# Routed sublayers: a tile count for each scatter and gather, gathers in another order, first sums three tiles later

## The chip, the cores and the metric

The kernel runs on one core of one Trainium2 chip. Its engines work side by side, each through a list of instructions of its own, and meet at semaphores: TensorE (PE, matmuls), VectorE (DVE), ScalarE (ACT), GpSimd (POOL) and SyncE (SP, which issues most DMAs). The metric is the device time of one execution; of the kernel before, three were timed: 3501.96, 3505.65 and 3505.97 us, with a median of 3505.65 us.

## The reference, cut to what matters

A decoder of four layers, three sublayers each, every one followed by a residual sum and a layer norm, on 128 x 64 = 8192 tokens of 128 numbers. The change touches the first sublayer (`moe_first`) and the last (`moe_last`). Both send each token to experts out of eight, two in the first and one in the last:

```python
logits = x @ gate_w + gate_b                      # first: top 2 of 8 experts
probs = jax.nn.softmax(logits, axis=1)
topw, topi = jax.lax.top_k(probs, K)
topw = topw / topw.sum(axis=-1, keepdims=True)
hid = jax.nn.gelu(jnp.einsum('nd,edf->enf', x, w1) + b1[:, None, :])
out = jnp.einsum('enf,efd->end', hid, w2) + b2[:, None, :]
...
buf = jnp.zeros((E * capacity + 1, D), dtype=x.dtype).at[slot].set(xf)   # last: top 1 with a capacity
h = jax.nn.gelu(jnp.einsum('ecd,edf->ecf', eb, W1) + b1[:, None, :], approximate=False)
y = jnp.einsum('ecf,efd->ecd', h, W2) + b2[:, None, :]
gathered = yf[jnp.minimum(slot, E * capacity - 1)]
out_flat = jnp.where(valid[:, None], gathered, 0.0) * combine_w[:, None]
```

Then x becomes the layer norm of x plus that output.

## The kernel before, in words

Both sublayers are built by `moe` (L665). The 64 tiles of 128 tokens are cut into three parts of 16, 32 and 16 tiles. For each part VectorE finds every token's slot, so that the tokens of one expert lie together in DRAM (`slot_x`), padded to slot tiles of 256 rows. GpSimd scatters the tokens there: one indirect DMA per tile of tokens and choice (`scatter`). The slot tiles of all parts then run through one long loop over j: SP loads the expert's weights and the tile's rows; TensorE turns the rows (`turn`), multiplies by the first matrix (`hidden`), ScalarE applies the gelu, TensorE multiplies by the second (`output`, two banks in turn), VectorE evicts the result (`evict`, L936, which counts `out_done` up), SP stores it to `slot_y`.

When all slot tiles of a part are stored, its tokens can be gathered back: per chunk of four token tiles, GpSimd issues one indirect DMA for each tile and choice (`gather`, L794), so eight a chunk in `moe_first` and four in `moe_last`, into one of two buffers `token_y`. VectorE sums the chunk with its residual and takes the moments (`combine`, L779, L581, L585), GpSimd makes the inverse standard deviation (`inverse_std`, L593, L595), VectorE normalises (L627).

What sets the order: each engine runs its list in order. On VectorE chunk c's `combine` stands right behind the eviction of slot tile `due(c)` and its normalisation behind the next eviction. While the tiles of part 1 run, the four chunks of part 0 are combined and part 2 is scattered; while those of part 2 run, the eight chunks of part 1 are combined. The last four chunks come after the loop in `moe_last`, and within the next sublayer in `moe_first` (`hand_over`).

Slot tiles per part are 23, 39 and 23 in `moe_first`, 15, 23 and 15 in `moe_last`; `reach` holds their running sums (0, 23, 62, 85 and 0, 15, 38, 53). So part 1's eight chunks are due at tiles 65, 67, 69, 72, 74, 76, 79, 81 of 85, and 41, 42, 43, 45, 46, 47, 49, 50 of 53.

On GpSimd `finish_chunk(c)` issues the gather of chunk c if it is its part's first, then that of chunk c+1 and then c's inverse standard deviation. Every second scatter waits for a count of evictions:

```python
if part and n % 2 == 0 and n:
    pool.wait_ge(out_done, reach[part - 1] + n * (NTS[part - 1] - 6) // pairs)
```

## Time and profile before

| what | value |
|---|---|
| median of three timed runs | 3505.65 us |
| profiled execution, its own time | 3499.41 us |
| span of the profiled execution | 3497.7 us |
| TensorE matmuls, busy | 2816.4 us, 81% of the span |
| VectorE, busy | 2183.7 us, 62% |
| ScalarE, busy | 1828.1 us, 52% |
| GpSimd, busy | 1834.9 us, 52% |
| `moe_first`, first to last eviction | 90.3 to 463.8 us |
| `moe_last`, first to last eviction | 3235.2 to 3456.3 us |

The span is the time from the first to the last recorded instruction; 1.7 us of the execution's own time lie around it. A busy share is an average over twelve sublayers with different limits, so it doesn't say what bounds a routed sublayer: for that the waits and timelines of its own stretch are read.

### The profile page before, as it was taken

How to read it: one execution, taken by the hardware profiler on the slowest of the kernel's cores; microseconds unless marked ns; L12 is line 12 of the kernel's file. 1: busy time of each engine (PE TensorE's matmuls, PEld its weight loads, DVE VectorE, ACT ScalarE, POOL GpSimd, SP SyncE). 2: the span in 40 equal slices, each digit the busy share in tenths (PEclk: the TensorE clock that was granted, in tenths of full speed). 3: DMA queues.
4: the chain of work that ended last, by engine and by line, in shares of the span. 5: the costliest groups of instructions: out<-in, count | busy, mean ns of one | idle time of the engine just before them, and what ended most of it. 6: DMA issues, size and time to landing. Idle time of an engine off the chain costs nothing. (4 is left out here: it accounts for less than half of the span.)

```text
span 3497.7 us, 83528 instructions
## 1 busy us (share of the span) xinstructions
PE 2816.4 (81%) x28622; PEld 1994.6 (57%) x28638; DVE 2183.7 (62%) x5986; ACT 1828.1 (52%) x3516; POOL 1834.9 (52%) x1742
## 2 busy tenths in 40 slices
PE   2989878978888699935449997996988769996994
PEld 2888755755555466613336664664444436665884
DVE  3022347568888488861458886777899767885124
ACT  0445347445555466601236665775466766762442
POOL 4652755347776554434665555664043755553436
PEclk9999988999998799955569998998999889996997
DMA  9877730201010212116511112221000012222774
GB/s 322 236 235 223 210 88 25 8 20 38 38 47 31 75 62 75 55 49 179 143 37 56 51 53 93 83 87 57 1 1 1 5 28 63 73 69 83 240 234 136
DMA packets 325163, 315.44 MB, mean 90 GB/s; under 512 B 111350, under 2 KB 244889, under 8 KB 324508
## 3 DMA queue, kind: packets, MB, share of 16 engines
q1 hardware_dynamic: 283244, 261.98, 24.8%
q0 software_dynamic: 16384, 33.59, 3.2%
q10 hardware_dynamic: 25264, 16.40, 1.6%
q8 instruction: 153, 2.51, 0.3%
q14 instruction: 118, 0.97, 0.1%
HBM read 167.28 MB, written 60.69 MB: 65 GB/s over the span
## 5 line engine op out<-in xcount | busy, mean ns | idle before, releaser
L936 DVE TENSOR_TENSOR moe_first_tile_y<-moe_first_out_ps,moe_first_expert_w 128x256 f32<-128x256 f32 x85 | 35.9, 422 | 277.1 <-PE moe_first_out_ps L1067 277.0
L1056 PE MATMUL moe_first_hid_ps<-moe_first_tile_xT,moe_first_expert_w 128*128 128x256 f32 x680 | 167.6, 391 | 14.2 <-ACT moe_first_hid L1118 14.2
L1870 POOL TENSOR_TENSOR causal_k_blocks<-causal_k_T,headmask 128x1024 f32<-128x1024 f32 x64 | 121.3, 1897 | 99.6 <-PE causal_scores L1480 94.0
L1870 POOL TENSOR_TENSOR alibi_k_blocks<-alibi_k_T,headmask 128x1024 f32<-128x1024 f32 x64 | 121.2, 1896 | 94.1 <-PE alibi_scores L1480 90.1
L1067 PEld LDWEIGHTS moe_first_out_ps<-moe_first_expert_w,moe_first_hid 128*128 128x128 f32 x1360 | 166.7, 193 | 6.1 <-issue 1.3
L794 POOL DMA_INDIRECT moe_first_token_y<-slot_y,moe_first_slots x128 | 124.3, 971 | 84.7 <-issue 64.7
L1067 PE MATMUL moe_first_out_ps<-moe_first_expert_w,moe_first_hid 128*128 128x128 f32 x1360 | 166.9, 276 | 1.1 <-ACT moe_first_hid L1118 1.1
L1137 POOL DMA_INDIRECT slot_x<-x_tok,moe_first_slots x128 | 124.9, 976 | 81.3 <-issue 37.4
L1870 POOL TENSOR_TENSOR full_k_blocks<-full_k_T,headmask 128x1024 f32<-128x1024 f32 x64 | 120.7, 1896 | 84.6 <-PE full_scores L1480 79.6
L1118 ACT ACTIVATE moe_first_hid<-moe_first_hid_ps,moe_first_expert_w 128x256 f32<-128x256 f32 x340 | 138.7, 471 | 41.6 <-PE moe_first_hid_ps L1056 41.5
L3163 PE MATMUL L_ffn_experts<-weights_odd,x_T 128*128 128x512 f32 x256 | 143.0, 642 | 12.4 <-ACT L_ffn_expert_out L3263 11.3
L1870 POOL TENSOR_TENSOR keys_k_blocks<-keys_k_T,headmask 128x1024 f32<-128x1024 f32 x64 | 120.9, 1899 | 45.7 <-PE keys_scores L1480 42.0
L1056 PEld LDWEIGHTS moe_first_hid_ps<-moe_first_tile_xT,moe_first_expert_w 128*128 128x128 f32 x680 | 126.3, 196 | 30.9 <-issue 16.5
L3086 DVE SCALAR_TENSOR_TENSOR L_ffn_combined<-L_ffn_expert_out,L_ffn_mix,L_ffn_combined 128x128 f32<-128x128 f32 x448 | 139.1, 373 | 4.0
L1870 POOL TENSOR_TENSOR diff_k_blocks<-diff_k_T,headmask 128x1024 f32<-128x1024 f32 x64 | 121.7, 1912 | 10.9 <-POOL diff_k_T L1857 5.9
L936 DVE TENSOR_TENSOR moe_last_tile_y<-moe_last_out_ps,moe_last_expert_w 128x256 f32<-128x256 f32 x53 | 22.5, 424 | 157.2 <-PE moe_last_out_ps L1067 157.2
L1727 DVE TENSOR_REDUCE keys_maxima<-keys_scores 128x8 f32<-128x512 f32 x128 | 87.8, 686 | 49.4 <-PE keys_scores L1480 48.5
L1624 ACT ACTIVATE diff_probs_T<-diff_pT 128x512 f32<-128x512 f32 x128 | 76.1, 595 | 79.6 <-PE diff_pT L1494 79.1
L1727 DVE TENSOR_REDUCE causal_maxima<-causal_scores 128x8 f32<-128x512 f32 x128 | 87.7, 686 | 45.8 <-PE causal_scores L1480 44.9
L1727 DVE TENSOR_REDUCE diff_maxima<-diff_scores 128x8 f32<-128x512 f32 x128 | 87.2, 681 | 46.5 <-PE diff_scores L1480 46.5
L1727 DVE TENSOR_REDUCE full_maxima<-full_scores 128x8 f32<-128x512 f32 x128 | 87.7, 685 | 45.2 <-PE full_scores L1480 44.2
L1727 DVE TENSOR_REDUCE alibi_maxima<-alibi_scores 128x8 f32<-128x512 f32 x128 | 87.7, 685 | 42.3 <-PE alibi_scores L1480 41.8
(568 smaller groups left out, 8805.8 us busy)
## 6 DMA issues: line engine op xcount, KB each, us to landing
moe_first_expert_w<-in_L_attn_experts SPq DMA_DIRECT2D x85, 578.0 KB
moe_last_expert_w<-in_L_ffn_experts SPq DMA_DIRECT2D x53, 578.0 KB
moe_first_tile_x<-slot_x SPq DMA_DIRECT2D x85, 128.0 KB
slot_y<-moe_first_tile_y SPq DMA_DIRECT2D x85, 128.0 KB
slot_x<-blank ACTq DMA_DIRECT2D x2, 4992.0 KB, 40.2
L_ffn_tile_x<-slot_x SPq DMA_DIRECT2D x32, 256.0 KB
slot_y<-L_ffn_tile_y SPq DMA_DIRECT2D x32, 256.0 KB
moe_last_tile_x<-slot_x SPq DMA_DIRECT2D x53, 128.0 KB
```

The costliest lines, as they stand in the source:

```text
L794: pool.indirect_dma_start(y_in[:, p, k, r, :], None, slot_y[part][0:NTS[part] * SLOT_TILE, :], bass.IndirectOffsetOnAxis(slots[:, part, r, ...
L936: dve.tensor_tensor(y_out[:, q, :, :], out_bank[q][:, 0:SLOT_TILE].rearrange("p (s d) -> p s d", s=SPAN), over(wall[:, j % RING, 2 * FF + ...
L1056: last = pe.matmul(hid_bank[h][:, SLOT_TILE * (b % 2):SLOT_TILE * (b % 2) + SLOT_TILE], wall[:, j % RING, 128 * b:128 * b + 128], xT[:, j ...
L1067: last = pe.matmul(out_bank[j % 2][:, D * s:D * s + D], hid[:, j % 2, b, TILE * s:TILE * s + TILE], wall[:, j % RING, FF + D * b:FF + D * ...
L1118: act.activation(hid[:, j % 2, b, :], hid_bank[b // 2][:, SLOT_TILE * (b % 2):SLOT_TILE * (b % 2) + SLOT_TILE], gelu, bias=wall[:, j % RIN ...
L1137: pool.indirect_dma_start(slot_x[part][:, :], bass.IndirectOffsetOnAxis(slots[:, part, r, t:t + 1], 0), net.x_tok[:, origin[part] + t, :], ...
L1624: act.activation(probs_T[:, t.p, 4 * g:4 * g + 4, :].rearrange("p k t -> p (k t)"), pT_bank[:, :], ACT.Copy)\
L1727: dve.tensor_reduce(maxima[:, t.p, heads], src, AX_X, ALU.max).then_inc(max_done, 1)
L1870: pool.tensor_tensor(k_blocks[:, t.p, :, :], keys.to_broadcast([128, 8, TILE]), lanes.to_broadcast([128, 8, TILE]), ALU.mult).then_inc(spr ...
L3086: last = dve.scalar_tensor_tensor(combined[:, p, k, :], expert_out[:, p, k, e, :], w, combined[:, p, k, :], ALU.mult, ALU.add)
L3163: pe.matmul(expert_bank[g][:, :], net.x_T[:, TILE * t:TILE * t + TILE], experts_s[:, 4 * g:4 * g + 4, :].rearrange("p e d -> p (e d)"), st ...
```

## The change

It has four parts, all in `moe`. Chunk sums of part 0 come later: `due` starts 6 tiles after the part's end and no longer 3 (tiles 29, 37, 45, 53 where it was 26, 34, 43, 52 in `moe_first`; 21, 25, 29, 33 where it was 18, 22, 27, 32 in `moe_last`). Each scatter of part 1, not every second, waits for a count of evictions, one tile more than before. Each gather of part 0 and 1 has a count of its own (`pace`), and in part 0 it is preceded by one scatter of part 2 (eight a chunk in `moe_first`, four in `moe_last`). And the gather of a chunk stands after the inverse standard deviation of the chunk before it. The last four chunks are left as they were.

```diff
-            return reach[part + 1] + 3 + chunks[part].index(c) * (NTS[part + 1] - 4) // len(chunks[part])
+            settle = 6 if part == 0 else 3
+            return reach[part + 1] + settle + chunks[part].index(c) * (NTS[part + 1] - settle - 1) // len(chunks[part])
...
-        def gather(pool, c, some):
+        def gather(pool, c, some, pace=None):
...
+                    if pace is not None:
+                        pace(k * top + r)
...
-                        if part and n % 2 == 0 and n:
-                            pool.wait_ge(out_done, reach[part - 1] + n * (NTS[part - 1] - 6) // pairs)
+                        if part == 1 and n:
+                            pool.wait_ge(out_done, 1 + n * (NTS[0] - 6) // (top * sizes[1]))
...
-                def finish_chunk(c):
-                    if c == chunks[part_of[c]][0]:
-                        gather(pool, c, range(PER))
-                    if c + 1 < CHUNKS and part_of[c + 1] == part_of[c]:
-                        gather(pool, c + 1, range(PER))
-                    tail.inverse_std(pool, c)
+                def gather_paced(c, scatters):
+
+                    if c and part_of[c] == part_of[c - 1]:
+                        begin, end = due(c - 1) + 1, due(c) - 1
+                    else:
+                        begin, end = reach[part_of[c] + 1], due(c) - 1
+
+                    def pace(i):
+                        pool.wait_ge(out_done, begin + i * (end - begin) // ROWS)
+                        scatter(2, scatters[len(scatters) * i // ROWS:len(scatters) * (i + 1) // ROWS])
+
+                    gather(pool, c, range(PER), pace)
...
+                share = top * sizes[2] // len(chunks[0])
+                for c in range(last_chunks[0]):
+                    gather_paced(c, range(share * c, share * (c + 1)) if part_of[c] == 0 else range(0))
+                    tail.inverse_std(pool, c)
```

The order on GpSimd in `moe_first`, where part 2's last scatter of before stands ahead of part 1's first gathers (a DMA of `token_y` is a gather, one of `slot_x` a scatter; a count behind a row stands for so many alike). Before:

```order
L1137 DMA slot_x<-x_tok,moe_first_slots 9984x128
L794 DMA moe_first_token_y<-slot_y,moe_first_slots 128x128 [waits moe_first_resid_summed,moe_first_slot_y_stored_odd,moe_first_slot_y_stored_even]
L794 DMA moe_first_token_y<-slot_y,moe_first_slots 128x128 x7
L794 DMA moe_first_token_y<-slot_y,moe_first_slots 128x128 [waits moe_first_resid_summed]
L794 DMA moe_first_token_y<-slot_y,moe_first_slots 128x128 x7
L593 TENSOR_SCALAR moe_first_ln_var_eps<-moe_first_ln_moments 128x4 [waits moe_first_ln_rstd_done,moe_first_ln_moments_done]
```

The same place on GpSimd now, from the last scatter of part 2 on:

```order
L1140 DMA slot_x<-x_tok,moe_first_slots 9984x128 [waits moe_first_out_done]
L797 DMA moe_first_token_y<-slot_y,moe_first_slots 128x128
L593 TENSOR_SCALAR moe_first_ln_var_eps<-moe_first_ln_moments 128x4 [waits moe_first_ln_rstd_done,moe_first_ln_moments_done]
L595 TENSOR_TENSOR moe_first_ln_rstd<-moe_first_ln_var_eps,minus_half 128x4 [waits moe_first_ln_var_eps_done]
L797 DMA moe_first_token_y<-slot_y,moe_first_slots 128x128 [waits moe_first_resid_summed,moe_first_out_done,moe_first_slot_y_stored_odd,moe_first_slot_y_stored_even]
L797 DMA moe_first_token_y<-slot_y,moe_first_slots 128x128 [waits moe_first_out_done] x7
L593 TENSOR_SCALAR moe_first_ln_var_eps<-moe_first_ln_moments 128x4 [waits moe_first_ln_rstd_done,moe_first_ln_moments_done]
```

Sixteen gathers stood ahead of chunk 4's inverse standard deviation, now there are eight; the eight of chunk 5 have moved behind it, and so it goes on to chunk 11.

The order on VectorE in `moe_first`, from the first eviction (L936) to the second chunk's sum. Before:

```order
L936 TENSOR_TENSOR moe_first_tile_y<-moe_first_out_ps,moe_first_expert_w 128x256 x27
L779 SCALAR_TENSOR_TENSOR moe_first_resid_sum<-moe_first_token_y,moe_first_weights,x_tok 128x128 x4
L779 SCALAR_TENSOR_TENSOR moe_first_resid_sum<-moe_first_token_y,moe_first_weights,moe_first_resid_sum 128x128 x4
L581 BN_STATS moe_first_ln_stats<-moe_first_resid_sum 128x6 x4
L585 BN_AGGR moe_first_ln_moments<-moe_first_ln_stats 128x2 x4
```

The same place on VectorE now, up to the first sum:

```order
L939 TENSOR_TENSOR moe_first_tile_y<-moe_first_out_ps,moe_first_expert_w 128x256 x30
L780 SCALAR_TENSOR_TENSOR moe_first_resid_sum<-moe_first_token_y,moe_first_weights,x_tok 128x128 x4
L780 SCALAR_TENSOR_TENSOR moe_first_resid_sum<-moe_first_token_y,moe_first_weights,moe_first_resid_sum 128x128 x4
L581 BN_STATS moe_first_ln_stats<-moe_first_resid_sum 128x6 x4
L585 BN_AGGR moe_first_ln_moments<-moe_first_ln_stats 128x2 x4
```

Thirty evictions stand ahead of the first sum where there were 27; within part 1 and after it VectorE's order is the same as before.

## Rows read from the trace of the kernel before

**Rows 1.** Waits of TensorE, 85:360 and 3235:3406: us in total, times, longest.

```profile
PE moe_first_turn_ps L1045 <- DMA moe_first_tile_x<-slot_x: 14.4, 20, 2.6
...
PE moe_last_turn_ps L1045 <- DMA moe_last_tile_x<-slot_x: 11.8, 17, 2.2
```

**Rows 2.** Waits of VectorE, 360:464 and 3405:3457, same columns.

```profile
DVE moe_first_tile_y L936 <- PE moe_first_out_ps L1067: 38.0, 12, 7.6
DVE x_tok L627 <- POOL moe_first_ln_rstd L595: 18.4, 7, 3.9
...
DVE moe_last_resid_sum L779 <- DMA moe_last_token_y<-slot_y,moe_last_slots: 5.4, 3, 2.5
```

**Rows 3.** Timeline of VectorE in `moe_first`: start, length, instruction, idle before it.

```profile
198.48 0.42 DVE L936 TENSOR_TENSOR moe_first_tile_y<-moe_first_out_ps,moe_first_expert_w 128x256 f32<-128x256 f32 x1 [3.69 <-PE moe_first_out_ps L1067]
199.35 1.14 DVE L779 SCALAR_TENSOR_TENSOR moe_first_resid_sum<-moe_first_token_y,moe_first_weights,x_tok 128x128 f32<-128x128 f32 x4 [0.44 <-DMA moe_first_token_y<-slot_y,moe_first_slots]
...
207.79 1.12 DVE L627 TENSOR_SCALAR x_tok<-moe_first_resid_sum,moe_first_ln_moments,moe_first_ln_rstd 128x128 f32<-128x128 f32 x4 [4.33 <-POOL moe_first_ln_rstd L595]
...
241.60 1.11 DVE L627 TENSOR_SCALAR x_tok<-moe_first_resid_sum,moe_first_ln_moments,moe_first_ln_rstd 128x128 f32<-128x128 f32 x4 [1.19 <-POOL moe_first_ln_rstd L595]
...
347.69 0.42 DVE L936 TENSOR_TENSOR moe_first_tile_y<-moe_first_out_ps,moe_first_expert_w 128x256 f32<-128x256 f32 x1 [3.31 <-PE moe_first_out_ps L1067]
...
366.46 1.14 DVE L779 SCALAR_TENSOR_TENSOR moe_first_resid_sum<-moe_first_token_y,moe_first_weights,x_tok 128x128 f32<-128x128 f32 x4 [2.39 <-issue]
...
443.48 1.13 DVE L779 SCALAR_TENSOR_TENSOR moe_first_resid_sum<-moe_first_token_y,moe_first_weights,x_tok 128x128 f32<-128x128 f32 x4
...
450.96 1.13 DVE L779 SCALAR_TENSOR_TENSOR moe_first_resid_sum<-moe_first_token_y,moe_first_weights,x_tok 128x128 f32<-128x128 f32 x4
...
463.78 0.43 DVE L936 TENSOR_TENSOR moe_first_tile_y<-moe_first_out_ps,moe_first_expert_w 128x256 f32<-128x256 f32 x1 [3.54 <-PE moe_first_out_ps L1067]
```

**Rows 4.** Timeline of GpSimd in `moe_first`.

```profile
165.42 0.96 POOL L1137 DMA_INDIRECT slot_x<-x_tok,moe_first_slots  x1 [0.30 <-issue]
186.34 0.98 POOL L794 DMA_INDIRECT moe_first_token_y<-slot_y,moe_first_slots  x1 [19.96 <-DMA slot_y<-moe_first_tile_y]
...
195.13 0.94 POOL L794 DMA_INDIRECT moe_first_token_y<-slot_y,moe_first_slots  x1 [0.30 <-issue]
...
360.94 0.95 POOL L794 DMA_INDIRECT moe_first_token_y<-slot_y,moe_first_slots  x1 [0.30 <-issue]
...
371.93 0.25 POOL L593 TENSOR_SCALAR moe_first_ln_var_eps<-moe_first_ln_moments 128x4 f32<-128x4 f32 x1
...
373.50 1.15 POOL L794 DMA_INDIRECT moe_first_token_y<-slot_y,moe_first_slots  x1 [0.19 <-issue]
...
382.46 0.94 POOL L794 DMA_INDIRECT moe_first_token_y<-slot_y,moe_first_slots  x1 [0.30 <-issue]
...
447.20 0.23 POOL L593 TENSOR_SCALAR moe_first_ln_var_eps<-moe_first_ln_moments 128x4 f32<-128x4 f32 x1 [3.01 <-DVE moe_first_ln_moments L585]
```

**Rows 5.** Timeline of VectorE in `moe_last`, sums of chunks 4, 6 and 11.

```profile
3405.85 1.13 DVE L779 SCALAR_TENSOR_TENSOR moe_last_resid_sum<-moe_last_token_y,moe_last_weights,x_tok 128x128 f32<-128x128 f32 x4
...
3417.32 1.14 DVE L779 SCALAR_TENSOR_TENSOR moe_last_resid_sum<-moe_last_token_y,moe_last_weights,x_tok 128x128 f32<-128x128 f32 x4 [2.45 <-DMA moe_last_token_y<-slot_y,moe_last_slots]
...
3451.33 1.13 DVE L779 SCALAR_TENSOR_TENSOR moe_last_resid_sum<-moe_last_token_y,moe_last_weights,x_tok 128x128 f32<-128x128 f32 x4
```

**Rows 6.** Timeline of GpSimd in `moe_last`.

```profile
3408.39 0.23 POOL L593 TENSOR_SCALAR moe_last_ln_var_eps<-moe_last_ln_moments 128x4 f32<-128x4 f32 x1 [4.45 <-DVE moe_last_ln_moments L585]
...
3409.95 1.09 POOL L794 DMA_INDIRECT moe_last_token_y<-slot_y,moe_last_slots  x1 [0.19 <-issue]
...
3413.86 0.96 POOL L794 DMA_INDIRECT moe_last_token_y<-slot_y,moe_last_slots  x1 [0.30 <-issue]
```

**Rows 7.** Busy times by window: PE, PEld, DVE, ACT, POOL, PEclk, DMA, GB/s.

```profile
432.00:438.00 6.00, 2.79 (x23) 2.37 (x22) 1.45 (x5) 1.79 (x5) 5.04 (x6) 1.00 0.74 204
438.00:444.00 6.00, 6.00 (x30) 5.36 (x29) 0.86 (x3) 2.60 (x7) 4.52 (x5) 0.72 0.54 157
```

More of the change, by code:

```diff
@@ L1129, in _ @@
             def _(pool):
+                ROWS = PER * top
                 def scatter(part, some):
-                    pairs = top * sizes[part]
                     for n in some:
                         t, r = divmod(n, top)
-                        if part and n % 2 == 0 and n:
-                            pool.wait_ge(out_done, reach[part - 1] + n * (NTS[part - 1] - 6) // pairs)
+                        if part == 1 and n:
+                            pool.wait_ge(out_done, 1 + n * (NTS[0] - 6) // (top * sizes[1]))
                         pool.indirect_dma_start(slot_x[part][:, :],
@@ L1139, in scatter @@
                                                 net.x_tok[:, origin[part] + t, :], None).then_inc(scattered[part], 16)
-                def finish_chunk(c):
-                    if c == chunks[part_of[c]][0]:
-                        gather(pool, c, range(PER))
-                    if c + 1 < CHUNKS and part_of[c + 1] == part_of[c]:
-                        gather(pool, c + 1, range(PER))
-                    tail.inverse_std(pool, c)
-                for part in range(parts):
+                def gather_paced(c, scatters):
[7 more added lines that the diff above has]
+                    gather(pool, c, range(PER), pace)
+                for part in range(2):
                     pool.wait_ge(net.cleared[part], 16)
@@ L1151, in _ @@
                     pool.wait_ge(planned, 2 * part + 2)
-                    pairs = top * sizes[part]
-                    if part < 2:
-                        scatter(part, range(pairs))
-                        continue
-                    turns = len(chunks[part - 2])
-                    for n, c in enumerate(chunks[part - 2]):
-                        finish_chunk(c)
-                        scatter(part, range(pairs * n // turns, pairs * (n + 1) // turns))
-                for some in chunks[max(parts - 2, 0):]:
-                    for c in some:
-                        if not hand_over or c not in last_chunks:
-                            finish_chunk(c)
+                    scatter(part, range(top * sizes[part]))
+                pool.wait_ge(net.cleared[2], 16)
+                net.await_rows(pool, 2)
+                pool.wait_ge(planned, 6)
+                share = top * sizes[2] // len(chunks[0])
+                for c in range(last_chunks[0]):
+                    gather_paced(c, range(share * c, share * (c + 1)) if part_of[c] == 0 else range(0))
+                    tail.inverse_std(pool, c)
+                if not hand_over:
+                    gather(pool, last_chunks[0], range(PER))
+                    for c in last_chunks:
+                        if c + 1 < CHUNKS:
+                            gather(pool, c + 1, range(PER))
+                        tail.inverse_std(pool, c)
         if not hand_over:
```

## The prediction

> **What bounds the kernel now.** I read the page's slices first: both routed sublayers keep TensorE nearly full and the DMA engines mostly busy, so either could set the pace there. Then the waits. Up to the end of part 1's tiles TensorE waits mostly for the load of a tile's rows, 14.4 us in `moe_first` and 11.8 us in `moe_last` [rows 1]. In the last third the picture turns: there VectorE waits 38.0 us for TensorE's outputs and 18.4 us for GpSimd's inverse standard deviation, and in `moe_last` 5.4 us for gathered rows [rows 2]. The timelines of VectorE and GpSimd say why. A tile that nothing holds takes 0.42 + 3.31 = 3.73 us (the eviction at 347.69 us) [rows 3]. Over the eight chunks of part 1, sum to sum, VectorE needs (450.96 - 366.46) / 7 = 12.07 us per chunk [rows 3], though `due` puts 16 tiles into 7 gaps, 8.53 us a gap. The reader is to see in GpSimd's rows that this is its own length of a chunk: from one inverse standard deviation (371.93) over eight gathers (373.50 to 382.46 + 0.94 = 383.40) it goes straight to the next [rows 4]. So in this stretch GpSimd already sets the pace, with the gather of chunk c+1 running while VectorE sums chunk c.
>
> **The change, part by part.**
>
> *Gather order in part 1 (the main term).* Before, `finish_chunk` issues the gather of chunk c+1 and then the inverse standard deviation of chunk c; afterwards gather c+1 stands behind the inverse standard deviation of c. That one waits for c's moments, so it waits for c's sum, so for c's gather. Gather and sum no longer overlap, although two buffers are there. Behind the waiting instruction on GpSimd stand the next gathers; VectorE waits for these in `combine`; behind that stand the evictions; and TensorE, two output banks ahead, waits for them. The cycle of one chunk is then a sum of four links. For `moe_first`:
> - sum to the inverse standard deviation's start: 447.20 - 443.48 = 3.72 us [rows 3, 4];
> - from there to the first gather: 373.50 - 371.93 = 1.57 us [rows 4];
> - eight gathers: 383.40 - 373.50 = 9.90 us [rows 4];
> - from the last gather's end to the sum it lets go: 199.35 - (195.13 + 0.94) = 3.28 us for chunk 0, 366.46 - (360.94 + 0.95) = 4.57 us for chunk 4 [rows 3, 4]; `moe_last` shows 3417.32 - (3413.86 + 0.96) = 2.50 us [rows 5, 6]. I take 3.28, the middle one; 2.50 and 4.57 are the ends.
>
> That is 18.47 us (17.69 to 19.76), seven times 129.3 us (123.8 to 138.3), against 450.96 - 366.46 = 84.5 us before [rows 3]: +44.8 us (+39.3 to +53.8). The new tile counts in this part hold nothing: for a gap of two tiles `begin` and `end` are both the count that `combine(c-1)` has already passed. Two or three tiles need 7.5 or 11.2 us and lie inside the 14.75 us of the last three links, so TensorE's work is covered; if it were not, that is a rival below.
>
> No landing in these rows is under 2.50 us [rows 5, 6]. The Trainium skill's "DMA: Bandwidth & Descriptors", section "Anatomy of one DMA — SWDGE (gpsimd) path", puts a DMA of GpSimd at a fixed 2.0 us, mostly the receipt of the write, and its bytes over 436 GB/s; for a gather's 64 KB that is an estimate of 2.15 us, and by it the two chains would be 7 x 1.13 + 7 x 0.35 = 10.4 us shorter than I make them, 3566 us in all. The measured landings are longer, with the DMA engines this busy, and decide.
>
> For `moe_last`, four gathers a chunk: 3408.39 - 3405.85 = 2.54, then 3409.95 - 3408.39 = 1.56, then 3413.86 + 0.96 - 3409.95 = 4.87, and a landing of 2.50 us: 11.47 us [rows 5, 6]. Seven times 80.3 us, against 3451.33 - 3405.85 = 45.5 us before [rows 5]: +34.8 us. With 4.57 us of landing it is +49.3 us; its own landing is the nearest row, and I take it.
>
> *After the last of these sums.* In `moe_first` the last eviction follows the sum by 463.78 - 450.96 = 12.8 us [rows 3]. In the new order TensorE has two outputs ready by then; the links 3.72 + 1.57, the normalisation (1.12 [rows 3]) and one tile of 3.73 remain, 10.1 us: -2.7 us (0 to -3.8). In `moe_last` nothing is moved there: 0.
>
> *First sums three tiles later, chunk 0 of `moe_first`.* Before, chunk 0's inverse standard deviation stands behind sixteen gathers, and VectorE waits 4.33 us at 207.79; chunk 1's, not so queued, 1.19 us at 241.60 [rows 3]. The difference, 3.1 us, goes. What may be late next is the gather itself, now with eight scatters between its rows: from 186.34 [rows 4], sixteen at 1.26 us, plus 3.28, is 209.8 us; the new tile comes at 198.48 + 3 x 3.73 = 209.7 us [rows 3]. So nothing is left over. I take -3.1 us (0 to -4.3). In `moe_last` neither wait was there. Nobody reads these sums before the next sublayer.
>
> *Scatters with a count each.* Part 1's scatters stand 0.96 + 0.30 = 1.26 us apart to the last at 165.42 us [rows 4], and the formula asks for one per 17/64 of a tile, 0.99 us: GpSimd's own pace is the slower, the added counts hold nothing after the first. They do hold scatters 1 to 3 behind the first eviction, so the last starts 3 x 1.26 = 3.8 us later, at 169.2 us; the first gather starts at 186.34, so that is covered. SP's first load of part 1's rows waits for their landing, some 3 us later than before at worst, for a tile that TensorE turns three tiles later. Only part 2's 48 scatters are truly spread. All that pacing can take away is TensorE's waiting for tile loads, 14.4 + 11.8 = 26.2 us [rows 1]. Against that stands 3.8 us of loss, were the three late scatters to crowd later loads. A third of the 144 scatters is spread and still issued in pairs, so I take -3 us, nearer to zero.
>
> Sum: 44.8 - 2.7 - 3.1 + 34.8 - 3 = +70.8 us. The profiled execution took 3499.41 us (span 3497.7 and 1.7 around it), which makes 3570.2; the median of the runs shown is 6.24 us above that execution, so 3505.65 + 70.8 = 3576.4 us. With all low ends, 39.3 - 3.8 - 4.3 + 34.8 - 26.2 = +39.8 us, 3545 us; with all high ends, 53.8 + 49.3 + 3.8 = +106.9 us, 3613 us.
>
> **The rivals.**
>
> *TensorE's clock takes over the chain.* In the window 432 to 438 us TensorE is busy for 2.79 of 6 us, and in the next the granted clock is 0.72 [rows 7], a mixture of 2.4 and 1.2 GHz. The new cycle leaves TensorE idle for longer in every chunk. If it stayed at 1.2 GHz, a tile would take 7.46 us: three tiles 22.4 against 18.47 us (twice in `moe_first`), two tiles 14.9 against 11.47 us (twice in `moe_last`), in sum 7.8 + 6.9 = +14.7 us: 3591 us. Against it: two tiles are already done when the sum begins, and that mostly hides the excess. "TensorE: Matmul & The Clock Gate", section "HAM oscillation — how this bites in real kernels", of the Trainium skill warns of just this: waits between bursts of matmuls bring back the throttled clock every time. The row agrees that the clock falls there.
>
> *Faster: early transfers were the bound.* The place is the load of each tile's rows while scatters and gathers share the DMA engines. If even spacing takes away all 26.2 us, and the 4.3 and 2.7 us go too, and part 1's gathers come early enough to cost nothing, the time is 3505.65 - 33 = 3472 us. It decides once the new chain lengthens a cycle by less than 33 / 14 = 2.4 us; the rows give 18.47 - 12.07 = 6.4 and 11.47 - 45.5 / 7 = 5.0 us. Even with a landing of nothing it would be 3.1 and 2.5 us.
>
> *The change doesn't do what it says.* None of the paced counts hold anything beyond the first few, and scatters stay as dense as before. Then the terms of -3 and -3.1 us fall away and 3583 us remain; the order of the gathers alone sets the time.
>
> *Half of the chain is covered.* If the wait in `moe_first` is mostly time in which VectorE was idle anyway (38.0 + 18.4 = 56.4 us there [rows 2]), only `moe_last`'s +34.8 us stays: 3540 us. Against it: that idle time is already inside the 84.5 us that I subtract.
>
> **How the numbers follow.** Forecast 0.66 (own range 3545 to 3600), clock 0.10, inert pacing 0.08, half covered 0.07, faster 0.06, and 0.03 that gains and losses meet. The likeliest gives 3576 us. The range reaches from half covered to the high end less what is improbable, 3538 to 3608 us, with some 0.15 outside. A measurement of this kernel tells 0.2%, some 7 us, from no change: slower has 0.91, the same 0.03, faster 0.06.
>
> **What would show it.** Right: in part 1 of both sublayers GpSimd's gathers begin some 0.2 us after each inverse standard deviation and not before; sums stand 17.7 to 19.8 and 11.5 to 13.5 us apart; VectorE's wait before `combine` names the gather's DMA, in all seven cycles; TensorE's waits for the output bank grow there, and nowhere else. Chunk 0's 4.33 us shrink to some 1.2 us. TensorE's waits for tile loads stay above 20 us. Wrong: sums in part 1 at 12 and 6.5 us, or a shortening before 350 us of more than 26 us.

## The result, and the profile after

The changed kernel takes 3560.16 us (median of 8 runs, 3555.23 to 3568.04), the kernel before in the same comparison 3503.53 us. The ratio is 1.0166, with an interval of 1.0153 to 1.0179: 56.6 us slower. The forecast was 3576 us, of which 2.1 us are the different medians of the kernel before (3505.65 and 3503.53).

The page after begins with these rows: the span, busy time by engine, and 40 equal slices of the span with TensorE's granted clock and the DMA engines' busy share, both in tenths (9 is 90% or more).

```profile
span 3573.4 us, 83549 instructions
...
PE 2835.7 (79%) x28622; PEld 2008.7 (56%) x28638; DVE 2184.6 (61%) x5986; ACT 1830.3 (51%) x3516; POOL 1837.6 (51%) x1742
...
PEclk9999878999899699965569998997999889996996
DMA  9877531200101111116511112221000012214762
```

VectorE, ScalarE and GpSimd are busy for as long as before, to 3 us; TensorE's busy time is 19.3 us longer at a lower granted clock (0.893 of full speed on average, 0.900 before). Most of the added time is idle time. The profiled execution (3575.10 us) was longer than all eight timed ones, so its sum is not the timed difference. What can be read from it is where the time lies. VectorE's evictions mark the stages: the first tile, the first that part 1's chunks fall into, and the last, of `moe_first` and then of `moe_last`.

```profile
89.94 0.42 DVE L939 TENSOR_TENSOR moe_first_tile_y<-moe_first_out_ps,moe_first_expert_w 128x256 f32<-128x256 f32 x1 [23.68 <-PE moe_first_out_ps L1070]
...
367.50 0.42 DVE L939 TENSOR_TENSOR moe_first_tile_y<-moe_first_out_ps,moe_first_expert_w 128x256 f32<-128x256 f32 x1 [4.34 <-PE moe_first_out_ps L1070]
...
501.24 0.42 DVE L939 TENSOR_TENSOR moe_first_tile_y<-moe_first_out_ps,moe_first_expert_w 128x256 f32<-128x256 f32 x1 [5.77 <-PE moe_first_out_ps L1070]
...
3277.87 0.42 DVE L939 TENSOR_TENSOR moe_last_tile_y<-moe_last_out_ps,moe_last_expert_w 128x256 f32<-128x256 f32 x1 [9.62 <-PE moe_last_out_ps L1070]
...
3447.11 0.43 DVE L939 TENSOR_TENSOR moe_last_tile_y<-moe_last_out_ps,moe_last_expert_w 128x256 f32<-128x256 f32 x1 [3.43 <-PE moe_last_out_ps L1070]
...
3532.04 0.42 DVE L939 TENSOR_TENSOR moe_last_tile_y<-moe_last_out_ps,moe_last_expert_w 128x256 f32<-128x256 f32 x1
```

The differences of these rows, and of the same tiles' rows in the other profiles, make the table on which the rest of this document draws (us, one profiled execution each; tiles counted from 0):

| kernel | `moe_first` tiles 0 to 65 | tiles 65 to 84 | `moe_last` tiles 0 to 41 | tiles 41 to 52 | between the two |
|---|---|---|---|---|---|
| before | 273.4 | 100.1 | 170.3 | 50.8 | 2771.4 |
| after | 277.6 | 133.7 | 169.2 | 84.9 | 2776.6 |
| e1, order only | 271.9 | 132.8 | 168.6 | 83.5 | 2772.1 |
| e2, gathers ahead again | 276.1 | 96.1 | 167.6 | 48.7 | 2775.2 |
| e3, ahead in `moe_first` only | 274.2 | 99.7 | 171.8 | 85.1 | 2776.5 |
| e4, no tile counts | 269.6 | 131.3 | 167.2 | 83.5 | 2771.1 |
| e5, one tile of four ahead | 278.2 | 118.1 | 170.4 | 80.5 | 2770.1 |
| e6, later sums only | 272.5 | 97.4 | 175.8 | 49.9 | 2774.4 |
| e7, counts and interleaving only | 285.8 | 98.6 | 170.7 | 50.7 | 2769.2 |
| e8, extra loads | 283.8 | 150.3 | 170.6 | 83.9 | 2777.8 |
| e9, ahead, no counts | 270.6 | 97.4 | 167.9 | 49.5 | 2771.1 |
| e10, ahead, one chunk more handed on | 274.2 | 94.1 | 169.4 | 48.4 | 2786.5 |
| e11, as e10, no counts | 269.4 | 89.5 | 169.3 | 51.8 | 2798.6 |

The two stages of part 1's sums (columns two and four) grew by 33.6 and 34.1 us. The other columns scatter between kernels that do not differ there: the last one runs from 2769.2 to 2777.8 us without e10 and e11, which differ in it. So a few microseconds in one of these columns are not an effect.

The waits of VectorE in those two stages, first 366 to 502 and then 3450 to 3533 us (total, times, longest):

```profile
DVE moe_first_resid_sum L780 <- DMA moe_first_token_y<-slot_y,moe_first_slots: 56.0, 8, 11.1
DVE moe_first_tile_y L939 <- PE moe_first_out_ps L1070: 27.8, 4, 9.0
DVE x_tok L627 <- POOL moe_first_ln_rstd L595: 9.5, 8, 1.2
...
DVE moe_last_resid_sum L780 <- DMA moe_last_token_y<-slot_y,moe_last_slots: 51.4, 7, 9.5
```

Before, VectorE's waits there were for TensorE's outputs and for the inverse standard deviation [rows 2]. Now each sum waits for its gather. One whole cycle on GpSimd and VectorE, in that order, shows the four links:

```profile
372.90 0.23 POOL L593 TENSOR_SCALAR moe_first_ln_var_eps<-moe_first_ln_moments 128x4 f32<-128x4 f32 x1 [7.28 <-DVE moe_first_ln_moments L585]
373.21 1.04 POOL L595 TENSOR_TENSOR moe_first_ln_rstd<-moe_first_ln_var_eps,minus_half 128x4 f32<-128x4 f32 x1
374.44 1.16 POOL L797 DMA_INDIRECT moe_first_token_y<-slot_y,moe_first_slots  x1 [0.19 <-issue]
...
383.43 0.95 POOL L797 DMA_INDIRECT moe_first_token_y<-slot_y,moe_first_slots  x1 [0.30 <-issue]
389.69 0.23 POOL L593 TENSOR_SCALAR moe_first_ln_var_eps<-moe_first_ln_moments 128x4 f32<-128x4 f32 x1 [5.31 <-DVE moe_first_ln_moments L585]
...
369.17 1.14 DVE L780 SCALAR_TENSOR_TENSOR moe_first_resid_sum<-moe_first_token_y,moe_first_weights,x_tok 128x128 f32<-128x128 f32 x4 [1.24 <-DMA moe_first_token_y<-slot_y,moe_first_slots]
...
385.96 1.14 DVE L780 SCALAR_TENSOR_TENSOR moe_first_resid_sum<-moe_first_token_y,moe_first_weights,x_tok 128x128 f32<-128x128 f32 x4 [9.82 <-DMA moe_first_token_y<-slot_y,moe_first_slots]
```

Sum to inverse standard deviation 372.90 - 369.17 = 3.73 us; to the first gather 1.54; eight gathers to 383.43 + 0.95 = 384.38, 9.94; landing (from the last gather's end on GpSimd to the sum that it lets go) 385.96 - 384.38 = 1.58. The reader is to see 0.19 us between the inverse standard deviation and the first gather behind it, and 5.31 and 7.28 us in which GpSimd stands still; in [rows 4] it went from the one to the other without a gap.

### The profile page after: what moved, and what is told of

Read it like the earlier page. It is cut to its first block and busy times, and to the rows that moved or that the text cites. A ratio compares the mean times of both kernels' runs of the same rounds, so it can differ in the third digit from the quotient of the medians.

```text
span 3573.4 us, 83549 instructions
## 1 busy us (share of the span) xinstructions
PE 2835.7 (79%) x28622; PEld 2008.7 (56%) x28638; DVE 2184.6 (61%) x5986; ACT 1830.3 (51%) x3516; POOL 1837.6 (51%) x1742
## 5 line engine op out<-in xcount | busy, mean ns | idle before, releaser
L797 POOL DMA_INDIRECT moe_first_token_y<-slot_y,moe_first_slots x128 | 125.0, 977 | 73.2 <-issue 70.8
L1738 DVE TENSOR_REDUCE causal_maxima<-causal_scores 128x8 f32<-128x512 f32 x128 | 87.8, 686 | 45.8 <-PE causal_scores L1491 44.8
```

The source lines that it names most:

```text
L797: pool.indirect_dma_start(y_in[:, p, k, r, :], None, slot_y[part][0:NTS[part] * SLOT_TILE, :], bass.IndirectOffsetOnAxis(slots[:, part, r, ...
L1738: dve.tensor_reduce(maxima[:, t.p, heads], src, AX_X, ALU.max).then_inc(max_done, 1)
```

## The experiments

Theory: the loss is the chain of four links in part 1, because gather c+1 stands behind the instruction of GpSimd that waits for sum c. Rivals: the tile counts hold GpSimd back; the granted clock falls and sets the time; the later or interleaved early work costs something.

### The gather order alone (e1)

The kernel before, with this in `finish_chunk`:

```diff
 def finish_chunk(c):
+    if part_of[c] == 1:
+        gather(pool, c, range(PER))
+        tail.inverse_std(pool, c)
+        return
```

> The kernel before, with one thing moved: in part 1 of both sublayers the gather of a chunk stands behind the inverse standard deviation of the chunk before it. Nothing else of the change. Chain theory (gather, landing, sum and inverse standard deviation follow one another): part 1's sums 16.5 to 18.5 us apart in moe_first and 10.5 to 12 in moe_last, and 50 to 70 us more than before. Rival (the early part, its scatters and the later first sums, makes the time): within 5 us of before, sums some 12 and 6.5 us apart.

Measured: 3565.1 us, ratio 1.018 (1.0163 to 1.0197), +62.7 us on a median of 3502.45. The two stages are 132.8 and 83.5 us, like the changed kernel's. The order in part 1 alone does all of the loss.

### Everything but the gather order (e2)

The changed kernel, with the loop over chunks so. Part 0 keeps the changed order:

```diff
-    gather_paced(c, range(share * c, share * (c + 1)) if part_of[c] == 0 else range(0))
+    if part_of[c] == 0:
+        gather_paced(c, range(share * c, share * (c + 1)) if part_of[c] == 0 else range(0))
+    else:
+        if c == chunks[1][0]:
+            gather(pool, c, range(PER))
+        if part_of[c + 1] == 1:
+            gather(pool, c + 1, range(PER))
     tail.inverse_std(pool, c)
```

> The changed kernel with one thing taken back: in part 1 of both sublayers the gather of chunk c+1 is issued before c's inverse standard deviation again (and waits for no count of its own). Chain theory: the loss goes nearly whole, 3498 to 3510 us, within 7 us of before; sums some 12 and 6.5 us apart. Rival (the early part): 45 us or more above before.

Measured: 3495.77 us, ratio 0.9977 (0.9967 to 0.9987): 6.7 us faster than the kernel before. Both stages of part 1 are back, at 96.1 and 48.7 us. This version is faster than both kernels. The two runs fit together: e1's +62.7 us less these 6.7 are 56.0, where 56.6 was measured for the whole change. In part 0 the changed order does little harm: the sums of e2 in `moe_first` stand 34 us apart there (212.97, 247.68, 281.95 and 316.20 us) and none waits for its gather; in `moe_last`, some 18 us apart, two wait, for 0.16 and 2.33 us.

### The order taken back in the first sublayer only (e3)

As e2, under the condition `part_of[c] == 0 or not hand_over`, which leaves `moe_last` with the changed order.

> As the run before it, but the gather order is taken back in moe_first alone; moe_last keeps the changed order. Chain theory: moe_last's seven longer cycles remain, 28 to 38 us more than before. A rival in which one sublayer hides its chain: within 7 us of before, or 50 us and more above it.

Measured: 3532.66 us, ratio 1.0078 (1.006 to 1.0095). So `moe_last`'s chain alone is 3532.66 - 3495.77 = 36.9 us over e2, and `moe_first`'s 3560.16 - 3532.66 = 27.5 us. That is 30.2 us over the kernel before, within the 28 to 38 expected. By the ratios, which take each run against the kernel before in its own comparison, the two chains are some 35 and 31 us, and the intervals leave 7 to 8 us in either, so that they differ is not shown. The two sublayers add up, and neither hides the other.

### No tile counts (e4)

The changed kernel without the waits of GpSimd for `out_done`:

```diff
-    if part == 1 and n:
-        pool.wait_ge(out_done, 1 + n * (NTS[0] - 6) // (top * sizes[1]))
...
-    pool.wait_ge(out_done, begin + i * (end - begin) // ROWS)
```

> The changed kernel without any of the tile counts that scatters and gathers of GpSimd wait for (they hold no data back); order of instructions as in the changed kernel. Chain theory, with the counts inert: 50 to 65 us more than before, within 6 us of the changed kernel. Rival (the counts spread the transfers and so win back part of the loss): 10 us or more above the changed kernel. Rival (the counts hold gathers back and cost the time): 20 us or more below it.

Measured: 3560.7 us, ratio 1.0171 (1.0154 to 1.0188), the changed kernel's own time. The counts do move something. These are the last scatter of part 1 in the changed kernel, and then in e4:

```profile
169.09 0.96 POOL L1140 DMA_INDIRECT slot_x<-x_tok,moe_first_slots  x1 [0.31 <-issue]
```

```profile
149.16 0.96 POOL L1138 DMA_INDIRECT slot_x<-x_tok,moe_first_slots  x1 [0.30 <-issue]
```

Before it was at 165.42 [rows 4]. The first load of part 1's rows waits for all these scatters. TensorE's waits from 160 to 190 us, of the changed kernel and of e4:

```profile
PE moe_first_turn_ps L1048 <- DMA moe_first_tile_x<-slot_x: 4.3, 3, 2.9
```

```profile
PE moe_first_turn_ps L1048 <- DMA moe_first_tile_x<-slot_x: 0.3, 1, 0.3
```

A loss of 4 us is there to be seen, and yet the medians are alike. Counts neither cause the loss nor are worth anything that these times can tell.

### One tile of four ahead (e5)

If the chain is right, issuing a quarter of the gathers ahead must take a quarter of their time out of the cycle (the lines for part 1):

```diff
...
+    if part_of[c + 1] == 1:
+        gather(pool, c + 1, range(1))
     tail.inverse_std(pool, c)
+    if part_of[c + 1] == 1:
+        gather(pool, c + 1, range(1, PER))
```

> The changed kernel, but in part 1 the gathers of one tile of the next chunk (of its four) are issued ahead of the inverse standard deviation of the chunk at hand, the other three behind it. The chain theory takes each link from the changed kernel's rows: the cycle loses the gathers issued ahead and nothing else, so in moe_first 17.1 us less 2 x 1.25 = 14.6 us per chunk, in moe_last 11.4 less 1.25 = 10.1 us; over seven cycles each 17.5 + 8.8 = 26 us less than the changed kernel's 3560: 3534 us (3526 to 3542). Rival, that any lead hides the whole wait: about 3496, as with all four tiles ahead. Rival, that the loss comes from when the gathers may begin and not from how many stand behind: 3560, spacing unchanged.

Measured: 3551.51 us, ratio 1.0138 (1.012 to 1.0157): 8.7 us less than the changed kernel, not 26. In `moe_first` the spacing is as told: first sums from 371.21 to 473.94 us, 102.7 / 7 = 14.7 us where 14.6 was expected, and that stage is 118.1 us instead of 131 to 134. In one of the seven cycles the sum (at 459.65 us) does not wait for a gather: the third tile's eviction comes last there, after 8.44 us of waiting for TensorE. In `moe_last` the sums go from 3427.10 to 3502.33, 10.75 us, where 10.1 was expected and 11.4 was measured without the lead. There the landings after the third tile's gather run from 1.6 to 5.2 us, so what the lead took off the gathers the landing partly gave back. That explains `moe_last`; it does not explain the time. The two stages together, 198.7 us, are 16 to 20 us shorter than in e1, e4 and the changed kernel, and the timed median only 8.7. By the ratios it is 9.8 us, and the two intervals together reach from some 2 to 18 us, so the stages' 16 may still fit and the expected 26 do not. The mechanism in `moe_first` is confirmed by the spacing; the size in time is not, and why it fell short stays open.

### Later sums only (e6), counts and interleaving only (e7)

e6 is the kernel before with `settle = 6` for part 0; e7 is e2 with `settle = 3`.

> The kernel before with one edit: the sums of part 0's chunks fall due six tiles after part 0's outputs, not three. If the 6.7 us that the changed kernel gained apart from the gather order are the first chunk's wait of 4.3 us on VectorE and the waits it drags along: 3496 to 3499 us. If they come from spreading gathers and scatters over tiles: 3502, as before.

> The change without its gather order of part 1 (gathers one chunk ahead) and with the first sums of part 0 three tiles after its outputs again: only the tile counts and the interleaving of gathers and scatters are left. If the later sums are the gain: 3502 us, as before, or a little above since with three tiles and paced gathers chunk 0's gathers end later. If the interleaving is the gain: about 3496.

Measured: e6 3506.16 us, ratio 1.0008 (0.9997 to 1.0019); e7 3508.36 us, ratio 1.0012 (1.0002 to 1.0023). Neither half alone is worth e2's 6.7 us. For e7 the trace says why. This is chunk 0's sum on VectorE in e7:

```profile
210.34 1.14 DVE L780 SCALAR_TENSOR_TENSOR moe_first_resid_sum<-moe_first_token_y,moe_first_weights,x_tok 128x128 f32<-128x128 f32 x4 [7.83 <-DMA moe_first_token_y<-slot_y,moe_first_slots]
```

With scatters between them the gathers of chunk 0 are late for a sum that falls due three tiles after part 0, and VectorE waits 7.83 us for them, against 0.44 us before [rows 3]. With six tiles the wait is gone. So interleaving needs the later sums. What the two give together beyond that is not located: e2's profile is shorter than that of the kernel before in part 1's stages (4.1 and 2.0 us), whose order is the same in both, and e6 and e7 are nearly as short there (97.4 and 98.6 in `moe_first`) without a gain in time.

### More traffic during the chain (e8)

The landing was the link with the widest bounds. Here the DMA engines get more to do in that stage, by two loads of 578 KB into spare buffers per tile (shortened):

```diff
+    if hand_over and j >= reach[2]:
+        for q in range(2):
+            if j > reach[2]:
+                sp.wait_ge(spare_landed[q], 16 * (j - reach[2]))
+            sp.dma_start(spare[:, q:q + 1, :]..., experts[q:q + 1, :, :]...).then_inc(spare_landed[q], 16)
```

> The changed kernel, with two extra loads of 578 KB from the experts' weights into spare buffers at each tile of moe_first's last part, which nothing reads. It asks whether the landing of the last gather of a chunk (1.6 to 2.8 us in the changed kernel, where the DMA engines stood at 0.48 of the time, 2.5 to 4.6 in the kernel before at 0.69) follows the load on the DMA engines. If it does: the busy share of that stage rises towards 0.8 or more, landings to 3 us and more, and the sums stand 18.5 us apart or more. If the landing has a length of its own: it stays at 1.6 us and the sums at 17.1 us, with the tiles' own loads late instead.

Measured: 3599.79 us, one run. The window 366 to 490 us of the changed kernel and then of e8 (length, busy time of PE, PEld, DVE, ACT and POOL, granted clock, DMA share, GB/s):

```profile
366.00:490.00 124.00, 87.69 (x508) 78.11 (x506) 39.71 (x161) 37.30 (x94) 63.46 (x70) 0.83 0.48 142
```

```profile
366.00:490.00 124.00, 82.21 (x431) 70.87 (x431) 33.58 (x135) 34.69 (x85) 54.18 (x60) 0.82 0.81 283
```

And one cycle of e8, the gathers of GpSimd and the sum of VectorE that they let go:

```profile
458.87 1.16 POOL L799 DMA_INDIRECT moe_first_token_y<-slot_y,moe_first_slots  x1 [0.19 <-issue]
...
467.83 0.94 POOL L799 DMA_INDIRECT moe_first_token_y<-slot_y,moe_first_slots  x1 [0.30 <-issue]
...
473.00 1.14 DVE L782 SCALAR_TENSOR_TENSOR moe_first_resid_sum<-moe_first_token_y,moe_first_weights,x_tok 128x128 f32<-128x128 f32 x4 [12.85 <-DMA moe_first_token_y<-slot_y,moe_first_slots]
```

The eight gathers still take 9.90 us; the landing is 473.00 - 468.77 = 4.23 us, and over the seven cycles 3.98 to 5.03. The sums stand (512.36 - 374.37) / 7 = 19.7 us apart, instead of 17.1. More load on the DMA engines made the landing longer, and the cycle grew with the landing. This reading is within the profiles; the one time is compared with nothing.

### Without counts, and with one chunk more handed on (e9, e10, e11)

In e2 GpSimd is hardly ever idle in `moe_first`'s part 1: from 366 to 449 us it waits for VectorE's moments only twice, 2.6 us in all. One chunk of e2 on GpSimd:

```profile
383.45 0.94 POOL L797 DMA_INDIRECT moe_first_token_y<-slot_y,moe_first_slots  x1 [0.30 <-issue]
384.42 0.26 POOL L593 TENSOR_SCALAR moe_first_ln_var_eps<-moe_first_ln_moments 128x4 f32<-128x4 f32 x1
384.76 1.04 POOL L595 TENSOR_TENSOR moe_first_ln_rstd<-moe_first_ln_var_eps,minus_half 128x4 f32<-128x4 f32 x1
385.99 1.16 POOL L797 DMA_INDIRECT moe_first_token_y<-slot_y,moe_first_slots  x1 [0.19 <-issue]
...
395.98 0.26 POOL L593 TENSOR_SCALAR moe_first_ln_var_eps<-moe_first_ln_moments 128x4 f32<-128x4 f32 x1
```

395.98 - 384.42 = 11.56 us a chunk. e9 is e2 without the counts; e10 is e2 with the last chunk of `moe_first`'s part 1 given to the next sublayer too (`due` spreads the seven that are left); e11 is both. The line that hands it on:

```diff
-    last_chunks = chunks[-1]
+    last_chunks = (chunks[-2][-1:] if hand_over else []) + chunks[-1]
```

> The change with the gathers of part 1 one chunk ahead again and with every wait of GpSimd for a tile count taken out (scatters and gathers stay interleaved, first sums of part 0 six tiles after). In the trace the last scatter of part 1 ended at 150.1 us without counts, at 170.1 with the changed kernel's, at 166.4 with those of before, and the first tile of part 1 then came 3.9, 6.8 and 5.4 us after the one ahead of it or next to it. If that late scatter is a cost of the counts: 3 to 5 us less in each routed sublayer at most, so 3488 to 3494 us beside 3496 with the counts. If the counts are inert, or keep something else apart: 3496 or above.

> The change with the gathers of part 1 one chunk ahead again, and with the last chunk of moe_first's part 1 given to the next sublayer beside the four of its last part, so that seven chunks, not eight, are gathered and summed while moe_first's last tiles run. With gathers ahead GpSimd has no idle time there (eight gathers of 1.25 us and 1.57 us of the inverse standard deviation: 11.6 us per chunk, 93 us for eight, beside 19 tiles of 4.2 us, 80 us). If GpSimd is what bounds that stage: 8 to 12 us less, 3484 to 3489, unless the next sublayer pays for its fifth chunk, then 3496. If TensorE bounds it: 3496.

> Both of the edits that were made to the version with gathers ahead: no tile counts on GpSimd, and one chunk more given to the next sublayer. They act in different stages, so if each is worth what its theory says the gains add: 3478 to 3486 us. If both are inert: 3496.

Measured: e9 3494.81 us, ratio 0.9987 (0.9976 to 0.9998), which cannot be told from e2's ratio: in time the counts are inert here too. In the table's first column, though, the version without counts is the shorter in all three pairs, by 8.0 us (after, e4), 5.5 (e2, e9) and 4.8 (e10, e11). What takes that back is not shown.

e10 3509.1 us, 1.0029 (1.0017 to 1.004); e11 3511.64 us, 1.0041 (1.0027 to 1.0055): slower, where a gain was expected: some 18 and 19 us over e2 and e9 by the ratios. The last eviction of `moe_first` and the first probabilities of the `diff` attention, some sublayers on, show where, first in e2 and then in e10:

```profile
461.50 0.42 DVE L939 TENSOR_TENSOR moe_first_tile_y<-moe_first_out_ps,moe_first_expert_w 128x256 f32<-128x256 f32 x1 [3.54 <-PE moe_first_out_ps L1070]
...
745.32 0.69 DVE L1748 TENSOR_TENSOR diff_probs<-diff_scores,diff_maxima 128x512 f32<-128x512 f32 x1
```

```profile
458.21 0.42 DVE L940 TENSOR_TENSOR moe_first_tile_y<-moe_first_out_ps,moe_first_expert_w 128x256 f32<-128x256 f32 x1 [3.54 <-PE moe_first_out_ps L1071]
...
756.23 0.69 DVE L1749 TENSOR_TENSOR diff_probs<-diff_scores,diff_maxima 128x512 f32<-128x512 f32 x1
```

`moe_first`'s last stage is 2.0 us shorter, but from its end to that row it is 298.0 us instead of 283.8. The chunk handed on costs 14.2 us there, more than the 2.0 us that its leaving saved and more than the 11.56 us of its own work on GpSimd. GpSimd alone no longer bounds the stage there: in e10 it waits for VectorE's moments 7.6 us in three times (364 to 448 us). Of the 14.2 us some 8 can be placed: in the next sublayer TensorE stands idle ahead of a transposition (`L_xattn_xT`) for 8.78 and 7.39 us in e2, and for 8.76, 7.40 and 7.90 us in e10, once more for the one chunk more. What it waits for there the profile does not name.

## Why the prediction was right or wrong

**The main mechanism held.** e1 and e2 show it from both sides: the order of part 1's gathers alone makes the kernel slower, and without it the rest of the change makes it faster. In both sublayers of the changed kernel GpSimd's gathers begin 0.19 us after the inverse standard deviation, and the wait ahead of the sum names the gather's DMA in every cycle.

**The landing in `moe_first` was mis-sized.** The other links were 3.73, 1.54 and 9.94 us for 3.72, 1.57 and 9.90. The landing was taken as 3.28 us [rows 3, 4]; in the seven cycles it was 1.58, 2.48, 1.61, 1.62, 1.67, 2.77 and 1.55, a mean of 1.90. With the other three links that gives the measured 119.7 / 7 = 17.10 us where 18.47 was forecast (and 17.7 to 19.8 named as the sign of being right): 7 x 1.38 = 9.7 us too much. The step failed because the landing was read from rows of a busier time. Over the stage the DMA share fell from 0.69 (363 to 451 us before) to 0.48, since TensorE's tiles, and with them their loads, come more slowly in the new order. Around the landings themselves the difference is larger. From the start of a chunk's last gather to its sum, first the row of 3.28 us before and then the last of the seven cycles now (columns as in [rows 7], with the length ahead of them):

```profile
195.13:199.35 4.22, 3.64 (x27) 3.27 (x26) 0.43 (x2) 1.86 (x5) 3.31 (x4) 1.00 0.88 268
```

```profile
486.40:488.89 2.49, 1.67 (x15) 1.48 (x14) 0.00 (x1) 0.00 (x0) 0.94 (x1) 1.00 0.20 53
```

The share is 0.88 in the one and 0.20 in the other (0.17 to 0.29 in the seven cycles), and e8 shows that load makes the landing longer. The rows carried the old load into the new kernel.

By the Trainium skill's "DMA: Bandwidth & Descriptors", section "Anatomy of one DMA — SWDGE (gpsimd) path", the landing was an estimate of 2.15 us and the time 3566 us. That is nearer than the 3.28 us that I let decide. The section's fixed cost includes the setup, though, and so may begin with the gather's instruction, 0.95 us ahead of the point from which the landing is counted here. The runs show 1.54 to 1.67 us in nine of the fourteen cycles of the changed kernel, or 2.5 to 2.6 from the instruction's start, and 3.98 to 5.03 us in e8. One fixed figure fits neither; the measurements decide.

**`moe_last` came out as told, in part by luck.** Seven cycles took 3527.07 - 3447.45 = 79.6 us, forecast 80.3; the stage grew by 34.1 us (forecast 34.8). Inside them one landing was much longer. GpSimd's last gather and VectorE's sum:

```profile
3477.07 0.95 POOL L797 DMA_INDIRECT moe_last_token_y<-slot_y,moe_last_slots  x1 [0.30 <-issue]
...
3483.86 1.14 DVE L780 SCALAR_TENSOR_TENSOR moe_last_resid_sum<-moe_last_token_y,moe_last_weights,x_tok 128x128 f32<-128x128 f32 x4 [9.46 <-DMA moe_last_token_y<-slot_y,moe_last_slots]
```

That is 5.84 us, with the DMA engines at 0.85 from 3478 to 3484 us; the other six were 1.54 to 2.47, with a mean of 1.82, and only the one long landing brings the mean of all seven to 2.40, close to the 2.50 taken. It is no accident of this one trace: at the same chunk e1 and e4 have 4.24 and 4.19 us.

**TensorE's idle time was put down to the wrong wait.** I expected it at the output banks. The trace after names other waits of TensorE, from 366 to 502 and from 3450 to 3533 us, where the kernel before had 7.4 (366 to 464) and 7.5 us (3405 to 3457):

```profile
PE moe_first_route_ps L638 <- DVE x_tok L627: 32.8, 7, 7.2
...
PE moe_last_turn_ps L1048 <- DMA moe_last_tile_x<-slot_x: 28.9, 6, 8.9
```

In `moe_first` TensorE stands at the transposition of the normalised chunk. In `moe_last` it stands at a load of rows, and the sync engine's own waits (3446 to 3533 us; 29.8 us in 12 before, 3405 to 3457) name the reason: it issues loads in order behind the store of a tile that VectorE has not evicted.

```profile
SPq L996 <- DVE moe_last_tile_y L939: 64.3, 10, 10.8
```

The chain reaches TensorE in each case, so the sum did not suffer, but the marker that I named would have misled a reader.

**The term after the last sum failed, and there the clock cost time.** In `moe_first` the last eviction was to follow the last sum by 10.1 us instead of 12.8, a gain of 2.7. It followed by 501.24 - 488.89 = 12.35 us, a gain of 0.5; in e1 and e4 it is 12.34. The sum had put the last tile at 3.73 us, a tile at full clock. TensorE's matmuls of the last two tiles' outputs:

```profile
486.12 1.95 PE L1070 MATMUL moe_first_out_ps<-moe_first_expert_w,moe_first_hid 128*128 128x128 f32 x16
...
497.45 3.75 PE L1070 MATMUL moe_first_out_ps<-moe_first_expert_w,moe_first_hid 128*128 128x128 f32 x16 [1.14 <-ACT moe_first_hid L1121]
```

The same 16 matmuls took 1.95 us at a granted clock of 1.00 and 3.75 us at 0.50 (497.4 to 501.25 us), the 1.2 GHz level, after TensorE had stood idle for 7.12 us ahead of the transposition at 495.19 us. That is 1.8 of the 2.2 us that this term was off.

**The early terms.** Chunk 0's wait went as told, from 4.33 us [rows 3] to 1.16 us:

```profile
214.76 1.13 DVE L780 SCALAR_TENSOR_TENSOR moe_first_resid_sum<-moe_first_token_y,moe_first_weights,x_tok 128x128 f32<-128x128 f32 x4
...
219.88 1.37 DVE L627 TENSOR_SCALAR x_tok<-moe_first_resid_sum,moe_first_ln_moments,moe_first_ln_rstd 128x128 f32<-128x128 f32 x4 [1.16 <-POOL moe_first_ln_rstd L595]
```

The last scatter was forecast at 169.2 us and is at 169.09. That this is covered was wrong in the rows: TensorE's wait for the first rows of part 1 grew from 1.6 to 4.3 us (160 to 190 us). Its waits for tile loads, from which I took 3 us off, rose from 14.4 [rows 1] to 18.3 us in `moe_first` and from 11.8 to 12.0 in `moe_last`. The sum of the early terms, -6.1 us, is still close to the 6.7 us that e2 measures for all of the change but the order; but e6 and e7 show that it is not the sum of the two parts I named, and in the profiles it lies elsewhere. That the size came out is luck; its reason did not hold. Waits also came up that I had put at nothing: in part 0 of `moe_last` two sums wait for their gathers, 1.05 and 3.13 us, where before none did; what they cost is not shown.

**The balance.** In the changed kernel's trace the stage of `moe_first` grew by 33.6 us: 119.7 - 84.5 = 35.2 in the seven cycles, less 0.47 behind the last sum and 1.15 ahead of the first (the sum follows the first eviction by 1.67 us where it was 2.82). The forecast had 44.8 - 2.7 = 42.1. Over the three kernels with the changed order (after, e1, e4) the stages grew by 33.6, 32.6 and 31.1 us in `moe_first` and by 34.1, 32.7 and 32.8 in `moe_last`; the means are 32.4 and 33.2, together 65.6 us. Less e2's 6.7 that is 58.9 us, against 56.6 measured. The forecast was 42.1 + 34.8 - 6.1 = 70.8, 14.2 us too high: 9.7 of them in `moe_first` (the landing 9.7 too much and the term behind the last sum 2.2 too little; the rest is the 1.15 ahead of the first sum and the differences of the three traces), 1.6 in `moe_last`, 0.6 in the early terms, and 2.3 between the traces and the timed medians.

**The rivals.** The clock did fall: it had dropped between bursts before [rows 7], and is 0.83 over 366 to 490 us after, a mixture of 2.4 and 1.2 GHz, where 363 to 451 us had 0.94 before. It did not set the cycle: ahead of each of the fourteen sums VectorE had evicted the tile and stood waiting for the gather, 5.20 to 9.46 us in `moe_last` and 9.82 to 11.09 us in the five cycles of two tiles in `moe_first`. In its two cycles of three tiles it was close, 1.15 and 1.97 us. VectorE in the first of them, the third tile's eviction and the sum:

```profile
418.88 0.42 DVE L939 TENSOR_TENSOR moe_first_tile_y<-moe_first_out_ps,moe_first_expert_w 128x256 f32<-128x256 f32 x1 [8.68 <-PE moe_first_out_ps L1070]
420.45 1.14 DVE L780 SCALAR_TENSOR_TENSOR moe_first_resid_sum<-moe_first_token_y,moe_first_weights,x_tok 128x128 f32<-128x128 f32 x4 [1.15 <-DMA moe_first_token_y<-slot_y,moe_first_slots]
```

So the argument that two tiles are done when the sum begins held with little to spare. The Trainium skill's "TensorE: Matmul & The Clock Gate", section "HAM oscillation — how this bites in real kernels", was right that waits between bursts bring the lower clock (0.70 or 0.71 in four of the seven cycles of `moe_first`); the price that these traces show for it is the 1.8 us behind the last sum. That half of the chain is covered was ruled out by e3, where each sublayer's chain shows in full. That pacing does nothing was right of the counts as far as the times go (e4, e9), and the loss is the order's alone.

## What to carry to other kernels

On an engine that works in order, a prefetch must be issued ahead of the instruction that waits for the consumer of the one before; two buffers alone give no overlap, and the loss can be summed link by link from rows of the old trace. The link that depends on load, here the landing of a DMA, should be read at the load that the new schedule will have: a chain that slows the kernel also empties the DMA engines. Work moved from a full engine to a later stage pays only if a row shows idle time there; e10 paid 14.2 us there and saved 2.0.

## What the runs showed of the hardware

- The time from the end of the last of a chunk's gathers on GpSimd to the sum it lets go was longer where the DMA engines were busier from that gather's start to the sum: 1.55 to 2.77 us at shares of 0.17 to 0.29 (`moe_first`, after), 3.28 us at 0.88 (before), 3.98 to 5.03 us at 0.69 and more (e8), 5.84 us at 0.81 (`moe_last`, after). The share alone does not fix it: `moe_last` has 1.57 us at 0.52 and 2.47 us at 0.53, and 2.50 us at 0.96 before.
- GpSimd's own pace of issue did not follow the load: 1.25 us per gather at stage shares of 0.48 (after) and 0.81 (e8), the first after the inverse standard deviation 1.46 us.
- TensorE's granted clock fell to 0.50, the 1.2 GHz level, after 7.12 us of idle time at the end of `moe_first`, and 16 matmuls that take 1.95 us at 1.00 then took 3.75 us.
- Profiled executions of kernels that do not differ in a stretch of some 2770 us differ by up to 8.6 us there (2769.2 to 2777.8 us between the two sublayers), so effects of that size are read from repeated times and not from one trace.
